# Gate in token layout, edge bias added outside TensorE, residual added by GpSimd

### Which function is being tuned?

```python
# layer 0, for d in 0, 1 (A is the adjacency or its transpose, first 20 keys)
cond = A.sum(-1)                                  # 11 labels
vb = A @ w_bias + b_bias
aff = einsum('bnhd,bmhd->bnhm', qh, kh) * dh ** -0.5
w = softmax(where(cond[:, :, None, :] > 0, aff, NEG) + vb[:, :, None, :])
...
x = x + relu(self_feat + sum_of_both_directions)
# each of the six blocks; scale, shift and gate are rows of one sequence's condition
xn = (x - mean) * rsqrt(var + eps) * g + b
xm = xn * (1 + scale[:, None, :]) + shift[:, None, :]
y = attention(xm) @ Wproj     # or gelu(xm @ W1 + b1) @ W2
x = x + gate[:, None, :] * (y + out_bias)
```

### What does the change do?

The output product of a block is now computed with tokens on partitions: the activations are the stationary operand, in four tiles of 128 tokens, and the weight moves. VectorE multiplies by a gate that a DMA spreads over the tokens; GpSimd adds gate times bias to `x` earlier (`base`) and the gated product at the end (`residual`). The four transposes and VectorE's addition are gone. In layer 0 VectorE adds the edge bias, GpSimd subtracts the maximum and adds the two directions. LayerNorm's two small operations become reductions. The clearing of tiles and the setup of the modulation move mostly to ScalarE. The fixed orders of all engines are new.

```diff
-                            if a < 2:
-                                edges = edge_rep[s][rows_g, t, a].rearrange("p (b m) -> p b m", b=BT)
-                                pe.matmul(to[:, 0:NB * n].rearrange(...), ident[rows_g, rows_g],
-                                          edges.unsqueeze(2).broadcast_to([S, BT, GH, n]), start=True, stop=False, ...)
...
 # scores, vector engine
+                    if att < 2:
+                        edges = edge[s][:, att, :, 0:n].unsqueeze(2).broadcast_to([P, BT, GH, n])
+                        for g in range(PG):
+                            dve.tensor_tensor(dst[:, g]..., src[:, g]..., edges, ALU.add).then_inc(dve_step[s], 1)
+                        own(("added", a))
+                        dve.tensor_reduce(mx[s][:, pair], dst, AX_X, ALU.max).then_inc(dve_step[s], 1)
...
 # gpsimd
+                if kind == "base":
+                    pool.wait_ge(xn_ready[s], count(c, T * NBLK, T * (a + 1)))
+                    pool.wait_ge(gate_loaded[s], count(c, 16 * BT * NBLK, 16 * BT * (a + 1)))
+                    pool.tensor_tensor(x[s][:], x[s][:], gate[s][:, :, 1], ALU.add).then_inc(based[s], 1)
+                if kind == "residual":
+                    pool.wait_ge(y_ready[s], count(c, NBLK, a + 1))
+                    pool.wait_ge(based[s], count(c, NBLK, a + 1))
+                    pool.tensor_tensor(x[s][:], x[s][:], gated[s], ALU.add).then_inc(x_ready[s], 1)
+                if kind == "lower":
+                    pool.wait_ge(dve_step[s], count(c, OWN_STEPS, OWN[("max", a)]))
+                    pool.tensor_tensor(e, e, top.unsqueeze(2).broadcast_to([P, PG * BT * GH, NONGT]), ALU.subtract
+                                       ).then_inc(lowered[s], 1)
+                if kind == "graph_sum":
+                    pool.tensor_tensor(o[1][s], o[0][s], o[1][s], ALU.add).then_inc(gsum_ready[s], 1)
...
 # sync
+                if kind == "gates":
+                    if c >= NS or a:
+                        sp.wait_ge(x_ready[s], count(c, NBLK + 1, a + 1 if a else 0))
+                    for b in range(BT):
+                        sp.dma_start(gate[s][S * b:S * b + S]..., table[b].unsqueeze(0).broadcast_to([S, T, 2 * D])
+                                     ).then_inc(gate_loaded[s], 16)
...
 # LayerNorm and output, vector engine
-                    dve.tensor_scalar(neg_mean[s][:], mv[s][:, :, 0], -1.0, None, ALU.mult)
-                    dve.tensor_scalar(veps[s][:], mv[s][:, :, 1], EPS[a], None, ALU.add).then_inc(veps_ready[s], 1)
+                    dve.tensor_reduce(neg_mean[s][:], mv[EPS[a]][s][:, :, 0:1], AX_X, ALU.add, negate=True)
+                    dve.tensor_reduce(veps[s][:], mv[EPS[a]][s][:, :, 1:3], AX_X, ALU.add).then_inc(veps_ready[s], 1)
...
-                    dve.scalar_tensor_tensor(out=by_seq(yT[s][:]), in0=by_seq(bank(s, f"y{a}")), scalar=vec(OUT_BIAS[a]),
-                                             in1=seqs(mod[:, 3 * a + 2], c), op0=ALU.add, op1=ALU.mult).then_inc(y_ready[s], 1)
-                if kind == "residual":
-                    await_fill(dve, c, f"yT{a}")
-                    dve.tensor_tensor(x[s][:]..., bank(s, f"yT{a}"), x[s][:]..., ALU.add).then_inc(x_ready[s], 1)
+                    dve.wait_ge(gate_loaded[s], count(c, 16 * BT * NBLK, 16 * BT * (a + 1)))
+                    y = bank(s, f"y{a}").rearrange("p (t f) -> p t f", f=D)
+                    dve.tensor_tensor(gated[s], y, gate[s][:, :, 0], ALU.mult).then_inc(y_ready[s], 1)
...
 # tensor engine
-                        last = pe.matmul(bank(s, f"y{a}"), w[DOWN[a]][:, u], hT[s][u], start=(u == 0), stop=(u == nh - 1))
+                        for t in range(T):
+                            last = pe.matmul(bank(s, f"y{a}")[:, t * D:(t + 1) * D], hT[s][u][:, t * P:(t + 1) * P],
+                                             w[DOWN[a]][:, u], start=(u == 0 and t == 0), stop=(u == nh - 1), ...)
...
-                if kind == "residual":
-                    pe.wait_ge(y_ready[s], count(c, NBLK, a + 1))
-                    await_bank(pe, c, f"yT{a}")
-                    to_tokens(s, f"yT{a}", yT[s])
```

More of the change, by code:

```diff
@@ L99, in list_stages @@
         else:
-            stages += [("hidden", j * UNITS + u) for u in range(hidden)] + [("down", j)]
+            stages += [("base", j)] + [("hidden", j * UNITS + u) for u in range(hidden)] + [("down", j)]
         stages.append(("residual", j))
+        if j + 1 < NBLK:
+            stages.append(("gates", j + 1))
     return stages + [("store", 0)]
 STAGES = list_stages()
-EDGES = [("edges", 0), ("edges", 1), ("spread", 0)]
+EDGES = [("edges", 0), ("edges", 1)]
 AFTER_SELF = STAGES.index(("self", 0)) + 1
@@ L124 @@
 PARTS = {
[L125 to L130, removed]
+    "tensor": ("rowsum", "self", "keys", "vals", "scores", "values", "self_out", "norm", "gather", "project", "hidden", "down"),
+    "vector": ("rowsum", "edges", "softmax", "turn", "divide", "self_out", "graph_out", "stats", "project", "down", "modulate"),
     "scalar": ("self", "keys", "vals", "softmax", "gather", "norm", "hidden",
                ),
-    "gpsimd": ("edges", "keys", "stats", "modulate",
-               ),
-    "sync": ("spread", "vals", "xin", "next_adj", "next_x", "store"),
+    "gpsimd": ("edges", "keys", "lower", "graph_sum", "stats", "modulate", "base", "residual"),
+    "sync": ("vals", "xin", "gates", "next_adj", "next_x", "store"),
 }
@@ L160 @@
[L160 to L164, removed]
@@ L303, in build @@
         qT = per_stream(sb, "qT", [P, C])
+        gate = per_stream(sb, "gate", [P, T, 2, D])
+        row_bias = [gate[NS - 2 + k][:].rearrange("p t k f -> p (t k f)")[:, 0:NBLK * D] for k in range(2)]
+        row_bias = [t.rearrange("p (j f) -> p j f", f=D) for t in row_bias]
+        gates = nc.dram_tensor("gates", [B, NBLK, 2 * D], F32).ap()
         xT = xm0 = oT = k_all = turned_in
@@ L306, in build @@
         sfT = xm
-        found = yT = qT
+        found = qT
+        gated = [t[:].rearrange("p (t f) -> p t f", f=D) for t in qT]
         sf_plain = [t[:].rearrange("p t f -> p (t f)") for t in x]
         stats = per_stream(sb, "stats", [P, T, 6])
-        mv = per_stream(sb, "mv", [P, T, 2])
+        mv = {eps: per_stream(sb, f"mv{n}", [P, T, 3]) for n, eps in enumerate(sorted(set(EPS)))}
         veps = per_stream(sb, "veps", [P, T])
@@ L506, in _ @@
                          ).then_inc(modw_loaded, 16)
+            for k in range(2):
+                sp.dma_start(row_bias[k].rearrange("p j f -> p (j f)"), t_in["rows"][k].unsqueeze(0).broadcast_to([P, NBLK * D])
+                             ).then_inc(rows_loaded, 16)
             for c in range(2, NS):
@@ L514, in stage @@
                 s = c % NS
[L515 to L524, removed]
                 if kind == "vals":
@@ L538, in stage @@
                     sp.dma_start(turned_in[s][:], t_in["x_tok"][c]).then_inc(x_loaded[s], 16)
+                if kind == "mod":
+                    sp.wait_ge(rows_ready, 1)
+                    sp.dma_start(gates.rearrange("b j f -> b (j f)"), gate_rows[:].rearrange("p j k f -> p (j k f)")
+                                 ).then_inc(gates_stored, 16)
+                if kind == "gates":
+                    if c < NS and a == 0:
+                        sp.wait_ge(gates_stored, 16)
+                    if c >= NS or a:
+                        sp.wait_ge(x_ready[s], count(c, NBLK + 1, a + 1 if a else 0))
+                    table = gates[c * NB:(c + 1) * NB, a].rearrange("(t b) f -> b t f", b=BT)
+                    for b in range(BT):
+                        sp.dma_start(gate[s][S * b:S * b + S].rearrange("n t k f -> n t (k f)"),
+                                     table[b].unsqueeze(0).broadcast_to([S, T, 2 * D])).then_inc(gate_loaded[s], 16)
                 if kind == "next_adj":
@@ L561, in _ @@
             pool.memset(neg_half[:], -0.5)
+            for eps, tiles in mv.items():
+                for tile in tiles:
+                    pool.memset(tile[:], eps)
             pool.memset(zero_col[:], 0.0).then_inc(const_step, 1)
@@ L577, in stage @@
                         pool.wait_ge(count_ready[s], count(c, 1, 1))
+                        missing = edge[s][:, 0].rearrange("p b m -> p (b m)")
+                        pool.tensor_scalar(missing, missing, 0.0, -NEG, ALU.is_le, ALU.mult)
                         grid = adj_f[s].rearrange("p (q l) -> p q l", l=L)
@@ L626, in stage @@
                 s = c % NS
-                if kind == "mod":
+                if kind == "clear":
+                    dst = prob[a][:, NG - 1 if a == NS - 1 else 0:, :, NONGT:] if a < NS else vbd[a - NS + 1][:]
+                    dst = dst.rearrange("p g q m -> p (g q) m") if a < NS else dst.rearrange("p t q v -> p (t q v)")
+                    src = zero_col[:].unsqueeze(2) if a < NS else zero_col[:]
+                    act.activation(dst, src.broadcast_to(list(dst.shape)), ACT.Copy).then_inc(cleared, 1)
```

(40 more changed lines are left out.)

237 lines of the change are left out of this document (126 added, 111 removed).

### Where does the old version spend its time?

How to read it: one execution, slowest core, us unless ns; L and a number is a source line. 1 busy time by engine, 2 the same in 40 slices (tenths; PEclk the granted TensorE clock), 3 DMA queues, 4 the chain that set the end, 5 groups by cost and what they waited for, 6 DMA issues and landing times.

```text
span 614.7 us, 22934 instructions
## 1 busy us (share of the span) xinstructions
PE 536.2 (87%) x10166; PEld 315.8 (51%) x10166; DVE 486.0 (79%) x1087; ACT 362.6 (59%) x585; POOL 199.4 (32%) x220
## 2 busy tenths in 40 slices
PE   4757888697899899889999999986898999998997
PEld 1425565565455555445555565565555555455553
DVE  7975666867979878787897989987879859968943
ACT  2235412342478779767776657462569778867751
POOL 3444100421243343463346035030323352553120
PEclk9978755977799899999999999997699999997999
DMA  8502322210000002013223312411000000001001
GB/s 300 207 21 53 77 65 48 57 43 23 2 6 17 21 3 68 1 26 87 59 51 110 73 67 45 115 42 41 22 22 22 2 0 22 1 2 42 21 1 68
DMA packets 24962, 30.01 MB, mean 49 GB/s; under 512 B 11552, under 2 KB 15904, under 8 KB 24864
## 3 DMA queue, kind: packets, MB, share of 16 engines
q1 hardware_dynamic: 24400, 27.67, 15.9%
q10 hardware_dynamic: 432, 0.88, 0.4%
q0 software_dynamic: 32, 0.01, 0.3%
HBM read 16.35 MB, written 2.75 MB: 31 GB/s over the span
## 4 chain that ended last, share of the span: by engine, by line
PE 50%; DVE 26%; ACT 9%; issue 5%; POOL 4%; DMA 4%; SPq 1%; DVEq 0%; ACTq 0%; POOLq 0%
PE work L995 9%; PE work L1003 8%; PE work L949 7%; PE work L964 5%; PE work L906 4%; PE work L941 3%; ACT xn L676 3%; DVE prob L795 3%; PE work L863 3%; DVE mx L787 3%; PE work L914 3%; DVE prob L789 2%; PE work L909 2%; DVE stats L823 2%; PE work L977 2%
## 5 line engine op out<-in xcount | busy, mean ns | idle before, releaser
L599 POOL TENSOR_TENSOR rstd<-veps,neg_half 128x4 f32<-128x4 f32 x48 | 48.8, 1016 | 186.4 <-DVE veps L830 186.4
L676 ACT ACTIVATE xn<-x,nmr,rstd 128x128 f32<-128x128 f32 x192 | 78.8, 483 | 37.5 <-POOL nmr L601 37.5
L995 PE MATMUL work<-xm,w_layer 128*128 128x512 f32 x176 | 91.5, 629 | 5.0 <-POOL xm L606 4.7
L787 DVE TENSOR_REDUCE mx<-work 128x32 f32<-128x640 f32 (+1 forms) x64 | 65.0, 1016 | 32.7 <-PE work L949 32.6
L949 PE MATMUL work<-kbd,qT 32*32 32x80 f32 (+1 forms) x4096 | 76.2, 275 | 9.7 <-issue 7.9
L681 ACT ACTIVATE prob<-work,first 128x512 f32<-128x512 f32 x88 | 59.4, 685 | 42.4 <-PE work L995 41.9
L1003 PE MATMUL work<-prob,w_layer 128*128 128x512 f32 x176 | 82.5, 602 | 1.8 <-ACT prob L681 1.6
L795 DVE STREAM_TRANSPOSE prob<-prob 128x1024 f32<-128x1024 f32 x64 | 78.1, 1230 | 4.5 <-ACT prob L667 4.3
L949 PEld LDWEIGHTS work<-kbd,qT 32*32 32x32 f32 x4096 | 66.1, 114 | 30.3 <-issue 20.3
L606 POOL TENSOR_TENSOR xm<-turned_in,mod 128x512 f32<-128x512 f32 x48 | 50.7, 1056 | 92.6 <-DVE turned_in L835 92.5
L593 POOL TENSOR_TENSOR kbd<-turned_in,head_mask 128x640 f32<-128x640 f32 (+1 forms) x32 | 50.3, 1574 | 92.7 <-ACT turned_in L647 83.9
(11 more groups left out here) (116 smaller groups left out, 819.0 us busy)
## 6 DMA issues: line engine op xcount, KB each, us to landing
vbd<-v_ev SPq DMA_DIRECT2D x128, 72.0 KB, 2.1
kbd<-in_adj SPq DMA_DIRECT2D x8, 704.0 KB, 5.1
edge_rep<-spread SPq DMA_DIRECT2D x32, 80.0 KB, 2.3
turned_in<-in_x_tok SPq DMA_DIRECT2D x8, 256.0 KB, 3.2
out_x<-x SPq DMA_DIRECT2D x8, 256.0 KB, 2.2
turned_in<-in_x_feat SPq DMA_DIRECT2D x7, 256.0 KB, 6.3
w_layer<-in_weights SPq DMA_DIRECT2D x2, 768.0 KB, 14.7
prob<-in_modw SPq DMA_DIRECT2D x1, 768.0 KB, 11.0
```

The lines of the kernel that those rows point to most:

```text
L676: act.activation(xn[s][:, t], x[s][:, t], ACT.Identity, scale=rstd[s][:, t:t + 1], bias=nmr[s][:, t:t + 1]).then_inc(xn_ready[s], 1)
L787: dve.tensor_reduce(mx[s][:], src, AX_X, ALU.max).then_inc(dve_step[s], 1)
L995: pe.matmul(bank(s, f"h{j}.{u}"), w[UP[j]][:, 0, u * D:(u + 1) * D], xm[s][:], start=True, stop=True).then_inc(filled[s], 1)
```

### How long did it take before?

| quantity | before |
|---|---|
| times of two runs | 608.52 and 620.88 us |
| median | 614.7 us |
| profiled execution: time, span | 616.54 us, 614.7 us |
| granted TensorE clock, mean | 0.916 |
| PE busy | 536.2 us (87%), 10166 matmuls |
| DVE busy | 486.0 us (79%), 1087 instructions |
| ACT busy | 362.6 us (59%), 585 instructions |
| POOL busy | 199.4 us (32%), 220 instructions |
| DMA | 30.01 MB, 24962 packets |
| chain that ended last | PE 50%, DVE 26%, ACT 9%, issue 5%, POOL 4%, DMA 4% |

### Did it help?

The edit cost 2.2% of the run time.

The changed kernel took 624.96 us in the median of 11 runs (618.18 to 627.45), the kernel before 614.08 us in 10 runs (605.66 to 620.88). The ratio is 1.022, with a 95% interval of 1.0156 to 1.0283; it goes by the fast ones of each kernel's runs alone, as all ratios here do, and so is not quite the quotient of the medians. The change made the kernel slower, by about 11 us between the medians, where 567 us had been forecast; whether by more than 2% is open, as the interval holds 1.02. The profiled execution has a span of 625.2 us and a mean granted TensorE clock of 0.885 (0.916 before).

What follows compares the result with a forecast made beforehand. TensorE was taken to bound the kernel, VectorE next. Of TensorE's 57 us saving (30.9 and 30.9 us, less 5 us), 80% to 85% was to surface: 614.7 - 48 = 567 us, 8 times in 10 between 538 and 600 us.

Steps and rivals of the forecast that it cites:

- 80% to 85% of TensorE's saving: End of the chain: this part of TensorE's 57 us was to shorten the kernel, 614.7 - 48 = 567 us.
- The saving itself: TensorE: transposes back to token layout and edge-bias identity matmuls go, 30.9 us each, less 5 us allowed; about 57 us.
- the gate loads: DMA loads of gates: wanted only well after they are issued; no cost was given for them.
- identity matmuls for the edge bias: TensorE, edge bias in attention: taking these matmuls away was to save 30.9 us.
- the short output products: TensorE, output product in token layout: nearly the same cost as before, with 5 us allowed for it.
- GpSimd was dearer than forecast: GpSimd: additions, subtractions and sums of directions add about 150 us; it ends near 350 us, below the other engines.
- the shift that stood in for them: GpSimd: 48 `base` and 48 `residual` additions were priced at about 1.06 us each.
- the way in which the time might end higher: GpSimd's fixed order, with 150 us more, holds up the four streams: about 630 us; slower by over 2% had chance 0.10.

### Why was the prediction wrong?

The change was forecast to bring the kernel from 614.7 us to 567 us, and it took 624.96 us.

**Main cause: TensorE's instructions came too late.** TensorE receives its instructions in packets of 256, which start at least 3.3 us apart. Where scores and values, the many small matmuls of attention, follow each other closely (64 of the values, with 64 weight loads, last 0.8 to 1.2 us), it uses a packet up faster than the next arrives. Its idle time ahead of scores and values for which the profile shows no other wait grew from 13.6 us to 35.4 us, and each of its 24 longer gaps ended 2.3 to 3.0 us after a packet had started. With half as many score and value matmuls, each twice as wide, these gaps vanished and the changed kernel took 577.1 us, 48 us less; the kernel before, with the same edit, took 596.0 us and gained 18 us. The edit shortens scores and values themselves equally in both. So the number of instructions accounts for about 29 us of the 58 us between forecast and result: between the two kernels so edited, the change is a gain of 19 us. Of these 29 us some 18 us are idle time of TensorE, and some 10 us are other matmuls that ran shorter at a higher granted clock.

**The steps that failed.** The prediction let 80% to 85% of TensorE's saving reach the end, because TensorE and VectorE made up 76% of the chain of the kernel before. None of it did: TensorE was busy for 21 us less and idle for 31 us longer. The step took it that TensorE is kept only by its matmuls and by other engines. The same chain showed 5% of issue, and its waits of up to 3 us ahead of scores and values were not asked about. No row was read as a bound that shorter TensorE work could run into. The saving itself, put at 57 us, was the other step, as told below.

**What is left of the miss.** With the gaps gone in both kernels, the change gained 19 us and not 48 us. There TensorE's busy time differs by 31 us (513.0 and 481.6 us) and its idle time rises by 14.5 us, most of which was ended by ScalarE (12 to 25 us). This part was not followed further.

**Why the gaps grew** is narrowed down, not settled. It is not the traffic of the gate loads: with five of six of them taken away the gaps stayed at 36 us and the kernel took 621.8 us. It is not the missing identity matmuls for the edge bias: put back, they left the gaps at 37 us and cost 20 us, 645.6 us in all. It is not the short output products: with long ones the gaps were 34.5 us and the kernel took 620.5 us. The number of instructions is nearly the same before and after, 10,166 and 10,086 matmuls and 80 packets. What remains are the new fixed orders of the engines, and the transposes that went. An estimate from the traces weighs the two: TensorE's instructions, cut into packets of 256 and priced at the mean step of their groups, give about 18 packets with less than 3.5 us of work before and 31 after; the old order without transposes and identity matmuls would have 21. So most of the growth goes with TensorE's order. No run exchanged an order alone.

**TensorE's saving, forecast at 57 us, was 21 us busy.** Two terms were about right or slightly large: the short output products cost 6 us (5 us allowed), and the identity matmuls, whose row says 30.9 us, are worth 25 us (536.2 to 511.0 us without them in the kernel before, 514.8 to 539.9 us with them put back). Much of the rest lies in matmuls that the change does not touch, which took longer: the 192 transposes ahead of the blocks went from 39.3 to 44.4 us. The mean granted clock fell meanwhile from 0.916 to 0.885. The clock has two levels here, 2.4 and 1.2 GHz, and the traces put TensorE at the lower one for 105 us before and 145 us after, of which it was busy for 89 and 122 us. Sixty-four values took 1.19 us at the lower level and 0.77 us at the upper, and in runs of 128x512 matmuls the step was 853 ns and 430 ns. By these, the 33 us more of work at the lower level lengthened TensorE's work by 12 to 16 us; that is an estimate. Some falls stand right behind a gap: the clock fell at 386.7 us, at the end of a gap of 1.64 us. With half the score and value matmuls the changed kernel spent 94 us at the lower level. That the gaps are what lowered the clock is not shown by itself.

**GpSimd was dearer than forecast, and is not shown to be the cause.** Its additions of two whole tiles took 1.27 to 1.28 us, not the 1.06 us of the shift that stood in for them, and it ended at 375 us busy, not 350. It was named as the way in which the time might end higher. With the residual and the subtraction moved back to VectorE the kernel took 641.6 us, some 17 us longer than the change as it stands, so VectorE is the worse place for them here. What they cost on GpSimd was not measured by itself.

**The gate loads** were called harmless. In the changed kernel, taking all but a sixth of them away changed the time by about 3 us, within the noise. Added to the kernel before they cost 15 us (ratio 1.0255, 1.014 to 1.037), by a way that was not found, so the claim holds only for the changed kernel.

### What carries over to other kernels?

Where TensorE does many tiny matmuls, count instructions as well as busy time: idle TensorE time without a releaser that returns at a fixed number of instructions, just behind the starts of the instruction queue's packets, points to the supply as the limit in that stretch. Fewer, wider matmuls there were worth 48 us here, while 21 us less of busy time surfaced not at all. Before "issue" in a chain is read as such a limit, split it by engine: here less than half of it was TensorE's. And when a change brings new orders for all engines, forecast the orders as a change of their own.

### What did the runs show of the hardware?

The packets in which TensorE's instructions come were not expected to show. 8192 instructions fewer took 32 packets of 16 KB away (80 to 48), which is 256 in each, and the gaps return every 125 to 128 pairs of matmul and weight load. The packets start at least 3.3 us apart, and the 24 longer gaps of the changed kernel each end 2.3 to 3.0 us after the start of one. The Trainium skill ("Runtime: NRT & Kernel Launch", section "Instruction fetch mechanics") states the same block, 16 KiB or 256 instructions, and calls the cost of crossing a block mostly hidden. The trace agrees on the size. It disagrees on the cost: here single gaps last up to 3.4 us, and 35 us of them lie ahead of scores and values.

The gaps hardly depended on other traffic. With the gate loads they were 35.4 us, with a sixth of them 36.1 us; with those loads added to the kernel before, 12.4 us against 13.6 us.

GpSimd's addition of two tiles of 128x512 took 1.27 to 1.28 us and one with a broadcast operand 1.06 us, in the same run.
